# A decoder layer on one core: order of the routing's exponential, the LayerNorm statistics and the q/k split in the attention rounds

## The chip, the core and the metric

The kernel runs on 1 core of one Trainium2 chip. TensorE (PE) does matrix products into PSUM; VectorE (DVE), ScalarE (ACT) and GpSimd (POOL) work on SBUF, the first two on PSUM too; SyncE (SP) issues most transfers, ScalarE and GpSimd some. Each engine has a queue of its own that runs in order, and waits on semaphores where it needs another's result. The metric is the device time of one execution in microseconds, the median of several.

## What is computed

One decoder layer in f32 on 32 sequences of 128 tokens with 128 features, in three parts, each followed by a residual sum and a LayerNorm:

```python
x = layernorm(x + mamba2(x))                     # D_INNER 256, state 64, chunked scan
x = layernorm(x + cross_attention(x, ctx, ctx))  # 16 heads of 8, causal
x = layernorm(x + moe(x))                        # 8 experts of 512, 2 of them per token

def cross_attention(q, k, v):
    xq, xk, xv = proj(q, wq), proj(k, wk), proj(v, wv)
    scores = einsum('bhqd,bhkd->bhqk', xq, xk) / sqrt(8)
    probs = softmax(where(causal, scores, -inf))
    return einsum('bhqk,bhkd->bhqd', probs, xv) @ wo.T

def moe(x):
    w = softmax(x @ router_w.T)                  # the two largest per token are kept
    return sum(w[e] * ((silu(x @ gate[e].T) * (x @ up[e].T)) @ down[e].T) for e in kept)
```

## The kernel before

The order of the work on each engine is written out by hand, one function body per engine. There are three phases: the Mamba part (to about 185 us of the profiled execution), the attention with the routing of the tokens (to about 451 us), and the experts. At the end of the attention all engines pass a common point (`hand_over`), because the experts' weights take the place of the attention's tiles.

The attention goes by pairs of sequences, 16 of them, in rounds (`rounds_of_pairs`). A round n has two halves, j = 0 (the first half) and j = 1 (the second half); in each, every engine calls its own `half(n, p, turn, j, has)`, where p is the buffer of the pair (n modulo 2) and `has(k)` says whether pair n + k exists. A round is a software pipeline over five pairs:

- pair n + 2: `front_tr`, `front_qk` and `front_v` on TensorE turn its inputs and make q, k and v; ScalarE's `first_part` (L1088) rounds q and k to bf16, and VectorE's `split_qk` makes two further bf16 parts of the rest, so that three parts give q and k exactly enough. It has three steps: the remainder `qk_rest` (L1383), the middle part (L1385, a cast) and the third part (L1387). Each waits for the one before, by the semaphore `q_st`. When it stands at 3n + 3, SyncE's `spread` writes the parts to DRAM, and `restack` reads them back into `stack`, laid out by heads.
- the next half (pair n, j = 1, or pair n + 1, j = 0): TensorE makes its scores in four groups of four heads, `S_(0)` to `S_(3)` (mask product L826, then four products L829), into two PSUM banks in turn. VectorE's `reduce_max` (L1427) takes the row maxima of a group, and only then may TensorE overwrite the bank two groups later. `split_max` and `turn_max` (L837) turn the maxima, ScalarE copies them and sends them (`send_max`, L1175) into `stack`.
- pair n, half j: `scores_T` (L849, L852) makes the transposed scores in four groups, `T_(0)` to `T_(3)`, which already hold the maxima; ScalarE's `exps` (L1153) takes their exponentials.
- the half before: `values` (L865, L869), ScalarE's `invert` (two instructions), VectorE's `normalise` (L1443, writes `att`), TensorE's `out_proj` (L880), VectorE's `residual` (L1448, writes `xr`). Pair n - 1 is normalised in the second half: `ln_stats` (L1359 twice, a one-element memset as a spacer, L1362 twice), GpSimd's `ln_rstd`, and `ln_norm` (L1374).
- pair n - 2, the routing: `turn_x2` and `logits` on TensorE; on VectorE the chain `route_logits`, `route_top` (from L1465 on), `route_hot` (to L1478) at the end of the first half; `counts` on TensorE (L902 to L906), then `route_count` (L1483, L1485) on VectorE in the second half, and `route_rows` at its end, which sums the exponentials `ex` (L1493) that ScalarE makes (L1214). The slots go to GpSimd, which scatters the rows. ScalarE's `copy_row` (L1181, L1182) writes the rows of pair n - 1.

TensorE's order in a half is: S(0), `front_v` (second half), S(1), `counts` (second half), `values`, `turn_x2` (first half), S(2), S(3), `logits` (first half), T(0), T(1), `out_proj`, `front_tr` (first half), T(2), `turn_max`, T(3), `front_qk` (first half).

## Time and profile before

| | |
|---|---|
| median of 3 runs | 731.84 us (730.26 to 733.09) |
| the profiled execution | 733.58 us, its span 731.8 us |
| TensorE busy, share of the span | 638.9 us, 87% |
| VectorE busy | 459.0 us, 63% |
| ScalarE busy | 370.7 us, 51% |
| GpSimd busy | 285.9 us, 39% |
| mean granted clock of TensorE | 0.953 |

The profile is one execution. Busy times are those of the instructions; a share of the span is a mean over phases that differ. The median says what a change is worth, the profile's rows say where time is spent. Times of the trace count from the start of the span.

### The profile page before, as it was taken

The numbers are of one execution on the slowest core, as the hardware profiler recorded it, in microseconds if no ns is written. First come the engines' busy times: TensorE is split into PE (matmuls) and PEld (weight loads), VectorE is DVE, ScalarE is ACT, GpSimd is POOL, SyncE is SP. The second block draws the span as 40 slices with busy tenths as digits, with TensorE's granted clock in tenths as the row PEclk, the third lists the DMA queues.
The fourth block names the chain that finished last, engine by engine and source line by source line (L and its number), as shares of the span: only waits on it lengthen the run. The fifth ranks groups of instructions, "written<-read, shape, count | busy, mean of one in ns | idle before, by whom it ended". The sixth has DMA issues, their size and how long they took to land.

```text
span 731.8 us, 21100 instructions
## 1 busy us (share of the span) xinstructions
PE 638.9 (87%) x6511; PEld 549.7 (75%) x6558; DVE 459.0 (63%) x1633; ACT 370.7 (51%) x957; POOL 285.9 (39%) x453
## 2 busy tenths in 40 slices
PE   4999999998779899999999996789999999999920
PEld 4999999997557777777777775568888888888820
DVE  2557777777646877777887784744444444444535
ACT  2355555555234555565555553555555555555517
POOL 7157767674000223332322344213333333343333
PEclk9999999999689999999999998789999999999975
DMA  7999990002775555556555522711111111111145
GB/s 209 215 198 201 201 196 11 0 1 53 176 187 111 140 139 145 145 150 149 124 142 133 133 72 68 237 38 44 43 43 46 41 47 40 44 45 47 30 163 196
DMA packets 117835, 80.56 MB, mean 110 GB/s; under 512 B 43292, under 2 KB 106660, under 8 KB 117796
## 3 DMA queue, kind: packets, MB, share of 16 engines
q1 hardware_dynamic: 111204, 68.71, 42.3%
q0 software_dynamic: 4352, 8.99, 4.2%
q10 hardware_dynamic: 2240, 2.36, 0.9%
q8 instruction: 23, 0.38, 0.2%
q14 instruction: 16, 0.13, 0.1%
HBM read 40.06 MB, written 37.57 MB: 106 GB/s over the span
## 4 chain that ended last, share of the span: by engine, by line
PE 75%; DVE 8%; DMA 6%; issue 4%; ACT 3%; SPq 2%; POOL 0%; ACTq 0%; DVEq 0%
PE bank L999 14%; PE bank L1015 9%; PE bank L744 6%; PE bank L1006 5%; PE bank L849 4%; PE bank L852 3%; PE bank L829 3%; PE bank L725 3%; PE bank L826 3%; PE bank L865 2%; PE bank L869 2%; PE bank L770 2%; ACT f_o L1255 2%; DVE mx L1427 2%; PE bank L781 2%
## 5 line engine op out<-in xcount | busy, mean ns | idle before, releaser
L999 PE MATMUL bank<-w_all,xeh 128*128 x288 | 109.0, 420 | 0.0
L1427 DVE TENSOR_REDUCE mx<-bank 128x4 f32<-128x512 f32 x128 | 86.4, 685 | 35.4 <-PE bank L829 33.2
L327 POOL TENSOR_TENSOR spare_pool<-minus_half 1x1 f32<-1x1 f32 x88 | 16.2, 184 | 219.4 <-DVE y_out L1595 119.7
L1153 ACT ACTIVATE pT<-bank 128x512 f32<-128x512 f32 x128 | 72.3, 591 | 52.3 <-PE bank L852 52.3
L648 POOL DMA_INDIRECT parts<-y_out,part_i x72 | 70.8, 984 | 31.8 <-issue 30.4
L1015 PE MATMUL bank<-w_all,hT 128*128 x576 | 76.3, 275 | 0.9 <-DVE y_out L1595 0.9
L1015 PEld LDWEIGHTS bank<-w_all,hT 128*128 128x128 f32 x576 | 70.0, 192 | 1.3 <-issue 1.3
L628 POOL DMA_INDIRECT slots<-row,slot_i x64 | 62.7, 980 | 19.5 <-issue 19.2
L1588 DVE TENSOR_TENSOR hid<-sg,bank 128x512 f32<-128x512 f32 x72 | 49.5, 688 | 30.1 <-ACT sg L1242 27.1
L1247 ACT ACTIVATE hT<-bank 128x512 f32<-128x512 f32 x72 | 43.0, 597 | 40.8 <-PE bank L1006 40.8
L999 PEld LDWEIGHTS bank<-w_all,xeh 128*128 128x128 f32 x288 | 54.8, 190 | 11.5 <-issue 0.4
L829 PE MATMUL bank<-stack 72*128 72x128 bf16 x512 | 52.1, 226 | 7.7 <-DMA stack<-scr 3.4
L999 PE MATMUL bank<-w_all,xel 128*128 x144 | 56.9, 395 | 0.0
L829 PEld LDWEIGHTS bank<-stack 72*128 72x128 bf16 x512 | 41.4, 101 | 18.6 <-issue 2.8
L852 PEld LDWEIGHTS bank<-stack 74*128 74x128 bf16 x512 | 39.6, 97 | 15.6 <-issue 0.3
L1006 PEld LDWEIGHTS bank<-ident,hid 128*128 128x128 f32 x288 | 34.3, 140 | 22.1 <-issue 15.0
L1006 PE MATMUL bank<-ident,hid 128*128 128x128 f32 x288 | 44.0, 275 | 7.8 <-issue 7.8
L1235 ACT ACTIVATE xeh<-bank 128x128 fp32r<-128x128 f32 x72 | 20.0, 278 | 60.4 <-DVE y_out L1595 58.8
L852 PE MATMUL bank<-stack 74*128 74x128 bf16 x512 | 49.8, 219 | 0.2 <-issue 0.2
L849 PE MATMUL bank<-mask_k,ident_bf 128*128 128x512 bf16 x126 | 48.2, 383 | 0.6 <-DMA stack<-nm_T 0.6
L826 PE MATMUL bank<-mask_q,ident_bf 128*128 128x512 bf16 x84 | 34.1, 406 | 15.6 <-DVE mx L1427 10.4
L1594 DVE CAST part_i<-w_place 128x1 int32<-128x1 f32 x72 | 11.1, 154 | 54.5 <-PE bank L1015 54.5
(251 smaller groups left out, 1713.9 us busy)
## 6 DMA issues: line engine op xcount, KB each, us to landing
stack<-scr SPq DMA_DIRECT2D x192, 96.0 KB
slots<-pad_rows SPq DMA_DIRECT2D x8, 2145.0 KB, 28.6
xs_in<-slots SPq DMA_DIRECT2D x72, 65.0 KB, 1.8
y_in<-parts SPq DMA_DIRECT2D x16, 256.0 KB, 5.5
scr<-qk_part SPq DMA_DIRECT2D x16, 192.0 KB, 2.3
scr<-qk_part SPq DMA_DIRECT2D x32, 96.0 KB, 2.4
x_nat<-in_x_dram SPq DMA_DIRECT2D x8, 256.0 KB, 6.2
a_in<-x_nat SPq DMA_DIRECT2D x16, 128.0 KB
```

The lines of the kernel that those rows point to most:

```text
L628: nc.gpsimd.indirect_dma_start(out=slots, out_offset=bass.IndirectOffsetOnAxis(ap=slot_i[p][:, 2 * j + k:2 * j + k + 1], axis=0), in_=row[ ...
L648: nc.gpsimd.indirect_dma_start(out=parts, out_offset=bass.IndirectOffsetOnAxis(ap=part_i[q][:, 0:1], axis=0), in_=y_out[q][:, :], in_offse ...
L826: pe.matmul(b[:, :], ident_bf[:, :], mask_q[:, :, :], start=True, stop=False)
L829: last = pe.matmul(b[:, q * P:(q + 1) * P], stack[p][0][0:KROWS, j, h, :], stack[p][1][0:KROWS, j, h, :], start=False, stop=(q == HG - 1))
L849: pe.matmul(b[:, :], ident_bf[:, :], mask_k[:, :, :], start=True, stop=False)
L852: last = pe.matmul(b[:, q * P:(q + 1) * P], stack[p][1][:, j, h, :], stack[p][0][:, j, h, :], start=False, stop=(q == HG - 1))
L999: last = pe.matmul(b[:, :], xx[q][:, :], mine[:, w + part, :], start=(z_ == 0), stop=(z_ == 2))
L1006: last = pe.transpose(bank[3][:, c * P:(c + 1) * P], hid[q % 2][:, c * P:(c + 1) * P], ident[:, :])
L1015: last = pe.matmul(bank[4][:, 0:D], hT[q % 2][:, c * P:(c + 1) * P], mine[:, 0, c * P:(c + 1) * P], start=(c == 0), stop=(c == FC - 1))
L1153: nc.scalar.activation(pT[j][:, g, :], bank[4 + g % 2][:, :], ACT.Exp, scale=HD ** -0.5).then_inc(p_r, 1)
L1427: nc.vector.tensor_reduce(mx[j][:, HG * g:HG * g + HG], bank[2 + g % 2][:, :].rearrange("p (h k) -> p h k", h=HG), AX_X, ALU.max).then_inc ...
L1588: nc.vector.tensor_tensor(hid[q % 2][:, :], sg[q % 2][:, :], bank[2][:, :], ALU.mult).then_inc(m_hid, 1)
```

## The change

On VectorE, `ln_stats` of pair n - 1 moves from the second half (behind the first `reduce_max`) to the end of the first half, between the residual of the pair's second sequence and the routing's `route_top`. `split_qk` is split up: its first step stays in its place, the second `reduce_max` comes next, then its last step; the middle step becomes a ScalarE copy (`second_part`), which waits for the first step. The last step waits for ScalarE. On ScalarE the routing's exponential moves from the end of the second half to a place behind `copy_v`, ahead of `invert` and of the four `exps`; `second_part` stands behind it. The two pairs that are split in the Mamba phase keep the old order.

```diff
--- before.py
+++ after.py
@@ -318,6 +318,12 @@
             if not isinstance(v, int) or v > 0:
                 eng.wait_ge(s, v)
 
+        rest_of_qk = qk_rest[:, :, :].rearrange("p a (j s) -> p (a j) s", s=S)
+
+        def part_of_qk(p, i):
+
+            return qk_part[p][:, :, :, i, :].rearrange("p a j s -> p (a j) s")
+
         def wait_apart(eng, s, v, written=0):
 
 
@@ -1088,6 +1094,10 @@
                 nc.scalar.activation(qk_part[p][:, :, :, 0, :].rearrange("p a j s -> p (a j) s"),
                                      bank[1][:, :].rearrange("p (a s) -> p a s", s=S), ACT.Copy).then_inc(qa_r, 1)
 
+            def second_part(n, p, k):
+                act.wait_ge(q_st, 3 * n + 1)
+                nc.scalar.activation(part_of_qk(p, 1), rest_of_qk, ACT.Copy).then_inc(q_st, 1)
+
             for k, name in enumerate(("wq", "wk", "wv", "wo")):
                 act.wait_ge(s_wT, 4)
                 src, dst = bank[4][:, k * P:(k + 1) * P], wx_T[name][:, :]
@@ -1191,6 +1201,11 @@
                     first_part(*pair_at(n, p, turn, 2))
                 if j == 1 and has(1) and has(-1):
                     copy_v(n + 1, 1 - p)
+                if j == 1 and has(-2):
+                    act.wait_ge(rt, (n - 2) * RT + 5)
+                    nc.scalar.activation(ex[p][:, :, :], ex[p][:, :, :], ACT.Exp).then_inc(r_ex, 1)
+                if j == 1 and has(2) and has(0):
+                    second_part(*pair_at(n, p, turn, 2))
                 if bef:
                     invert(bn, bj)
                 if j == 0 and has(-2):
@@ -1209,9 +1224,6 @@
                     exps(n, j, 3)
                 if nxt:
                     send_max(nbuf[0], nbuf[1], 0 if j else 1)
-                if j == 1 and has(-2):
-                    act.wait_ge(rt, (n - 2) * RT + 5)
-                    nc.scalar.activation(ex[p][:, :, :], ex[p][:, :, :], ACT.Exp).then_inc(r_ex, 1)
                 if j == 1 and has(-1):
                     copy_row(*pair_at(n, p, turn, -1))
             act.wait_ge(c3, C2N)
@@ -1375,16 +1387,20 @@
                                                    r_ln[p][:, j:j + 1], ALU.subtract, ALU.mult)
                 last.then_inc(ln_d, 1)
 
-            def split_qk(n, p):
+            def split_rest(n, p):
                 dve.wait_ge(qa_r, n + 1)
                 qk = bank[1][:, :].rearrange("p (a s) -> p a s", s=S)
-                part = [qk_part[p][:, :, :, i, :].rearrange("p a j s -> p (a j) s") for i in range(NPART)]
-                rest = qk_rest[:, :, :].rearrange("p a (j s) -> p (a j) s", s=S)
-                nc.vector.tensor_tensor(rest, qk, part[0], ALU.subtract).then_inc(q_st, 1)
+                nc.vector.tensor_tensor(rest_of_qk, qk, part_of_qk(p, 0), ALU.subtract).then_inc(q_st, 1)
+
+            def split_last(n, p):
+                dve.wait_ge(q_st, 3 * n + 2)
+                nc.vector.tensor_tensor(part_of_qk(p, 2), rest_of_qk, part_of_qk(p, 1), ALU.subtract).then_inc(q_st, 1)
+
+            def split_qk(n, p):
+                split_rest(n, p)
                 dve.wait_ge(q_st, 3 * n + 1)
-                nc.vector.tensor_copy(part[1], rest).then_inc(q_st, 1)
-                dve.wait_ge(q_st, 3 * n + 2)
-                nc.vector.tensor_tensor(part[2], rest, part[1], ALU.subtract).then_inc(q_st, 1)
+                nc.vector.tensor_copy(part_of_qk(p, 1), rest_of_qk).then_inc(q_st, 1)
+                split_last(n, p)
 
             gate_bc(0, 0)
             gate_x(0, 0)
@@ -1503,14 +1519,14 @@
                 nxt, bef = has(1 if j else 0), has(0 if j else -1)
                 if nxt:
                     reduce_max(np_, nj, 0)
-                if j == 1 and has(-1):
-                    ln_stats(n - 1, 1 - p, NPAIR)
                 if j == 1 and has(-2):
                     route_count(n - 2, p)
                 if j == 1 and has(2) and has(0):
-                    split_qk(n + 2, p)
+                    split_rest(n + 2, p)
                 if nxt:
                     reduce_max(np_, nj, 1)
+                if j == 1 and has(2) and has(0):
+                    split_last(n + 2, p)
                 if j == 1 and has(-1):
                     ln_norm(n - 1, 1 - p, NPAIR)
                 if nxt:
@@ -1525,6 +1541,8 @@
                     split_max(np_, nj)
                 if bef:
                     residual(bn, bp, bj)
+                if j == 0 and has(-1):
+                    ln_stats(n - 1, 1 - p, NPAIR)
                 if j == 1 and has(-2):
                     route_rows(*pair_at(n, p, turn, -2))
                 if j == 0 and has(-2):
```

## Rows read from the trace of the kernel before

**Rows 1.** Waits from 200 to 460 us: who waited for whom, us, times, longest.

```profile
PE bank L826 <- DVE mx L1427: 10.4, 13, 0.8
...
DVE esum L1493 <- ACT ex L1214: 20.4, 14, 1.9
...
PE bank L826 <- DMA stack<-scr: 5.1, 2, 4.7
```

**Rows 2.** Windows, second and first half: us; PE, PEld, DVE, ACT, POOL busy; clock; DMA.

```profile
313.60:321.60 8.00, 6.92 (x115) 5.29 (x115) 6.74 (x22) 3.40 (x10) 0.94 (x3) 1.00 0.48 113
321.60:329.60 8.00, 7.84 (x121) 6.47 (x122) 5.69 (x26) 5.35 (x16) 4.09 (x5) 1.00 0.65 169
```

**Rows 3.** Timeline, second half: start, us, engine, line, operation, [idle before].

```profile
314.27 0.69 DVE L1427 TENSOR_REDUCE mx<-bank 128x4 f32<-128x512 f32 x1 [0.76 <-PE bank L829]
...
314.88 0.48 DVE L1359 BATCH_NORM_STATS2 stats<-xr 128x6 f32<-128x128 f32 x2
...
315.12 0.17 PE L906 MATMUL bank<-both,ones_b 128*128 128x8 bf16 x1
...
315.56 0.14 DVE L1483 TENSOR_TENSOR pos<-bank,base 128x16 f32<-128x16 f32 x1
...
316.02 0.69 DVE L1383 TENSOR_TENSOR qk_rest<-bank,qk_part 128x512 f32<-128x512 f32 x1
...
316.75 0.43 DVE L1385 CAST qk_part<-qk_rest 128x512 bf16<-128x512 f32 x1
...
317.20 0.69 DVE L1387 TENSOR_TENSOR qk_part<-qk_rest,qk_part 128x512 bf16<-128x512 f32 x1
...
317.81 0.68 DVE L1427 TENSOR_REDUCE mx<-bank 128x4 f32<-128x512 f32 x1
...
318.42 0.59 DVE L1374 TENSOR_SCALAR x_nat<-xr,mv,r_ln 128x128 f32 x2
...
318.56 0.39 PE L826 MATMUL bank<-mask_q,ident_bf 128*128 128x512 bf16 x1 [0.84 <-DVE mx L1427]
...
319.53 0.28 DVE L1443 TENSOR_TENSOR att<-bank,inv 128x128 f32<-128x128 f32 x1
```

**Rows 4.** Timeline of VectorE, the first half that follows, and the next maximum.

```profile
325.51 0.69 DVE L1427 TENSOR_REDUCE mx<-bank 128x4 f32<-128x512 f32 x1 [0.29 <-PE bank L829]
...
329.41 0.17 DVE L1478 TENSOR_TENSOR both<-hot 128x16 bf16<-128x16 f32 x1
...
330.31 0.69 DVE L1427 TENSOR_REDUCE mx<-bank 128x4 f32<-128x512 f32 x1 [0.72 <-PE bank L829]
```

**Rows 5.** Groups of ScalarE by form: busy us, mean ns of one, idle before.

```profile
L1088 ACT ACTIVATE qk_part<-bank 128x512 bf16<-128x512 f32 x16 | 9.5, 596 | 5.5 <-PE bank L708 5.5
...
L1198 ACT ACTIVATE x2T<-bank 128x256 f32<-128x256 f32 x16 | 5.9, 368 | 0.0
...
L1181 ACT ACTIVATE row<-x_nat 128x256 f32 x20 | 8.2, 410 | 0.5
```

**Rows 6.** Timeline: a send of maxima, and two TensorE waits for transfers.

```profile
264.90 0.65 ACTq L1175 DMA_DIRECT2D stack<-nm_T  x1
...
271.12 0.10 PEld L849 LDWEIGHTS bank<-mask_k,ident_bf 128*128 128x128 bf16 x1 [0.21 <-DMA stack<-nm_T]
...
424.17 0.39 PE L826 MATMUL bank<-mask_q,ident_bf 128*128 128x512 bf16 x1 [0.39 <-DMA stack<-scr]
```

**Rows 7.** Timeline of the last rounds and behind the hand-over.

```profile
438.75 0.18 PE L902 MATMUL bank<-both,before 128*128 128x8 bf16 x1 [1.11 <-DVE both L1478]
...
444.24 0.17 DVE L1493 TENSOR_REDUCE esum<-ex 128x2 f32<-128x16 f32 x1 [1.13 <-ACT ex L1214]
...
453.45 0.42 ACT L1181 ACTIVATE row<-x_nat 128x256 f32<-128x256 f32 x1 [3.20 <-DMA slots<-row,slot_i]
```

**Rows 8.** Windows, around the clock's lower level and the last rounds.

```profile
215.10:222.00 6.90, 5.71 (x73) 4.90 (x78) 4.13 (x12) 0.45 (x2) 0.92 (x2) 0.51 0.49 105
...
438.70:450.70 12.00, 8.28 (x172) 6.76 (x174) 5.82 (x35) 4.65 (x15) 5.24 (x9) 1.00 0.08 24
```

## Prediction, written before the result was known

> **What bounds the kernel now.** I read the list of waits for the stretch in which the edited code runs, then the windows of one round's two halves, then the timeline of that round on VectorE and TensorE.
>
> The waits come first because they say which idle time belongs to the engine that matters [rows 1]. TensorE waited 10.4 us in 13 places for VectorE's row maximum, 0.8 us at most. VectorE waited 20.4 us in 14 places for ScalarE's routing exponential; that is the larger number, but it is VectorE's.
>
> The windows show where TensorE has room [rows 2]: in a second half it is busy 6.92 of 8.00 us, in a first half 7.84 of 8.00 us. In a first half almost nothing can be won. The idle time to be had lies in the second half.
>
> The timeline shows which wait ends last there [rows 3]. TensorE's fourth score group (318.56) waited 0.84 us for the maximum of the second group, which VectorE began only at 317.81. Between the first maximum (314.27) and that one VectorE runs the statistics, the count and the three steps of the q/k split. The split belongs to pairs n + 2, so this wait exists in rounds 0 to 13; it is full-sized in the twelve that also route (n = 2 to 13). 12 x 0.84 = 10.1 us, and the rest of the 10.4 us is the thirteenth. So 10.1 us, 1.4% of the time, is all that these edits can take out of the rounds. The exponential's 20.4 us are not on this path: VectorE waits for it at the end of the second half and is afterwards early again, since its third maximum of the first half waits for TensorE (0.29 us at 325.51) [rows 4].
>
> **Part 1: the statistics move to the end of the first half.** They cost VectorE from 314.88 to 315.56, 0.68 us [rows 3]. In the first half they stand between the residual and `route_top`, so everything from there to the last routing step (329.41) comes 0.68 us later, and behind it the first maximum of the second half (330.31). That maximum waited 0.72 us for TensorE [rows 4]. So the move is hidden by this idle time with 0.04 us to spare. Where the cover is gone, the first maximum slips; it ends 0.69 us after its start, and the next instruction, the count, cannot start before TensorE's counting products, which end at 315.29, 1.02 us after the maximum's start [rows 3]. So another 0.3 us would still cost nothing. The same bound says what the move gives: the count starts at about 315.33 instead of 315.56, only 0.23 us of the 0.68. The remaining links of the routing chain wait on ScalarE or TensorE later and have slack. POOL gets the statistics earlier; its reciprocal root was not waited for in these rounds.
>
> **Part 2: the split is broken up.** Times from the first maximum's start (314.27 in the row, called 0). Before [rows 3]: remainder at 1.75, cast (0.43 us) at 2.48, third part at 2.93, second maximum at 3.54, normalising at 4.15, attention product at 5.26.
> After: the remainder keeps its 0.46 us from the count, so it starts at 1.06 + 0.46 = 1.52 and ends at 2.21. The second maximum follows at the pace of like instructions (0.61 us from start to start), at 2.13, and ends at 2.81. TensorE reaches the fourth score group at 318.56 - 0.84 - 314.27 = 3.45, so its wait of 0.84 us is gone, with 0.6 us to spare.
> The third part now waits for ScalarE's middle step. The trace has no ScalarE copy of 128x512 out of SBUF. Below, it is the same write out of PSUM, 0.597 us; above, two of the 128x256 SBUF copies, 0.82 us; in between, the PSUM step with the 0.04 us that SBUF adds in the 128x256 pair (0.410 against 0.368), 0.64 us [rows 5]. I take 0.65. ScalarE is otherwise free: behind it in the queue stands the inversion of the sums, which waits for TensorE anyway. With 0.1 us at each hand-over (an estimate, from gaps like that of 0.07 us between the maximum's end, 318.49, and TensorE at 318.56), the third part starts at 2.21 + 0.1 + 0.65 + 0.1 = 3.06. VectorE stands idle for 0.3 us before it. Then normalising at 3.67 and the attention product at 3.67 + (5.26 - 4.15) = 4.78, 0.48 us earlier than before.
> The output projection waits for this product, and behind it stand two more score groups. So TensorE waits 0.84 us less at the fourth group and about 0.36 us more at the projection: a round wins 0.48 us, with the ends of ScalarE's price 0.53 and 0.31. The twelve rounds win 5.8 us, with the ends 6.4 and 3.7.
> On ScalarE's price the Trainium skill ("VectorE: DVE Perf Modes", the section on the TRN2 errata) has 224 + 512 cycles at 1.2 GHz for such a copy, 0.61 us, an estimate by that page; the round would win 0.52 us by it. The same skill ("ScalarE: Activation LUTs", its rules for kernel authors) advises against plain arithmetic on ScalarE, and the rows agree on the price: 0.65 against 0.43 us.
>
> **Part 3: the exponential goes first.** It costs 0.22 us and runs where ScalarE was idle; its input comes from the routing chain, now 0.68 us later but still ahead of the second half. VectorE's 20.4 us of waits go. What becomes early is the row write and the scatters, by 1.1 to 1.9 us; no TensorE wait of a steady round ends on them, so I cost it at nothing there.
>
> **What takes back.** (a) The transfers. The split ends at 3.75 instead of 3.62, while rounds get shorter by 0.48 us, so the transfers of the split parts have 0.6 us less. In one round (424.17) TensorE already waits 0.39 us for them. The row maxima that ScalarE sends at 264.90 held TensorE at 271.12 for 0.21 us [rows 6]; there TensorE will arrive 0.84 us earlier. Where a transfer decides, nothing is won. Two rounds are seen in the rows; I take four, 4 x 0.48 = 1.9 us lost (ends: none, and eleven of twelve, 5.3).
> (b) Pair 15. After the last first half with scores, TensorE stands waiting for the end of the routing chain (1.11 us at 438.75) [rows 7]; with the statistics in front this is 0.68 us more, and the chain of the last pair follows from it: 0.7 us lost.
> (c) The hand-over to the experts comes another 0.68 us later, since the last statistics now stand before it. But what follows waits for a scatter until 453.45, and that scatter's slots were late by VectorE's wait of 1.13 us at 444.24 [rows 7]. Between 0 and 1.13 comes back; I take 1.13 - 0.68 = 0.4 us won.
>
> **The sum.** 5.8 - 1.9 - 0.7 + 0.4 = 3.6 us. The profiled execution took 733.58 us (span 731.8), 0.24% above the median of 731.84. 3.6 / 733.58 = 0.49%, so the median becomes 728.3.
>
> **Rivals.**
> A, the forecast: 728.3, its own range 727 to 730. For it: each step has a row.
> B, no more transfers bind than do now, and ScalarE is at its lower price: 6.4 x 11 / 12 - 0.3 = 5.6 us, 726.2. For it: steady transfers had time to spare. Against it: the transfers of a pair now start relatively later. The most that the rows allow, all 10.1 us, would be 721.7, but VectorE's chain doesn't reach that.
> C, transfers become the limit of most rounds: ScalarE's small send of the maxima gets in among the restacking transfers, which now end at the very moment of the send. With two of twelve rounds winning: 1.0 - 0.3 = 0.7 us, 731.1. For it: the 6.2 us that the send of 264.90 took. The Trainium skill ("DMA: Bandwidth & Descriptors", on issuing engines that are not separate queues) says that transfers issued from different engines interleave on the same sixteen; the late landing agrees, 6.2 us for 8 KB, but one row doesn't show what it met.
> D, slower: the longer wait ahead of pair 15 makes TensorE's clock fall earlier. From 215.1 to 222.0 it stood at its lower level (1.2 GHz, 0.51 in the row), at the time of the longest wait of TensorE for the transfers, 4.7 us [rows 1, 8]; from 438.7 to 450.7 it was at the upper level, with 8.28 us of busy time in 12 us [rows 8]. It decides if an idle time between 1.1 us, which was harmless, and 1.8 us tips it. At the lower level for half of that stretch it costs 4.1 us: 728.3 + 4.1 = 732.4; for all of it 8.3: 736.6. Against it: 0.84 us in each round never did it.
> That nothing happens needs the fourth group's wait to remain; the second maximum would have to be 0.6 us later than worked out. I fold this into C.
>
> **The chances.** A 0.50, B 0.22, C 0.18, D 0.10. The likeliest gives 728.3. The range has to reach down past B and up past C: 725.0 to 732.2. It leaves out the upper part of D and what might lie beyond B, under 2 in 10. The measurement can tell about 0.5% from no change, that is 728.2 and 735.5. Faster than that are B and nearly half of A: 0.22 + 0.23 = 0.45. Slower is the dear half of D: 0.05. The rest, 0.50, is within.
>
> **What the profile will show.** Right: no wait of the score mask's product for the row maximum in a round, and none of the exponentials' sum for ScalarE; VectorE waiting some 0.3 us for ScalarE's middle step, which takes about 0.65 us; the output projection waiting about 0.36 us for the attention product; rounds 0.48 us shorter; TensorE's wait for the routing chain near 438 longer by 0.7 us. Wrong: if the middle step takes over 0.9 us, if the first maximum of the second half is late by more than 0.3 us, if more transfers show as what ends TensorE's waits, or if the granted clock changes in another stretch than now.

## The result and the profile after

The change makes the kernel faster, by more than was forecast: 722.33 us median of six runs against 731.35 for the kernel before beside them, a ratio of 0.9877 with a 95% interval of [0.9844, 0.9911]. Two later comparisons of the unaltered changed kernel gave 0.9916 [0.9890, 0.9941] and 0.9927 [0.9901, 0.9954]. The mean of the three is 0.9907, 6.8 us; the forecast of 728.3 is 0.9951, 3.6 us. One run of the changed kernel (730.96 us), whose mean granted clock was 0.906 where the other five had 0.956 to 0.964, is left out of the ratio; without it the median is 722.09. The profiled execution took 719.82 us (span 718.0).

The line numbers have moved: L826 is now L832, L829 L835, L880 L886, L902 L908, L1198 L1213, L1427 L1443, L1443 L1459, L1493 L1509. The waits from 200 to 460 us, which answer to [rows 1] (us in total, times, longest):

```profile
ACT qk_part L1099 <- DVE qk_rest L1393: 15.7, 14, 1.2
...
PE bank L832 <- DMA stack<-scr: 4.5, 4, 3.7
...
PE bank L908 <- DVE both L1494: 2.5, 2, 1.6
...
PE bank L886 <- DVE att L1459: 2.1, 7, 0.3
```

TensorE's 10.4 us at the mask product for the row maximum are gone, and so are the 20.4 us of VectorE for the exponential. (The product behind it, L835, still shows 1.8 us in 11 places of 0.2 us at most; the same product had 2.9 us in 18 places before.) In their place TensorE waits 2.1 us for the attention product (L886 <- L1459). ScalarE's 15.7 us cost nothing: it is early for a step that used to be VectorE's.

The two halves of one round, which answer to [rows 2]: 15.34 us instead of 16.00, and TensorE is busy 7.40 of 8.00 us in the second half (6.92 before).

```profile
307.67:315.67 8.00, 7.40 (x121) 5.73 (x122) 6.93 (x23) 4.77 (x12) 0.02 (x1) 1.00 0.51 118
315.67:323.01 7.34, 7.29 (x116) 6.09 (x116) 5.19 (x25) 4.57 (x14) 4.93 (x7) 1.00 0.67 188
```

The second half on the timeline, which answers to [rows 3]:

```profile
308.34 0.69 DVE L1443 TENSOR_REDUCE mx<-bank 128x4 f32<-128x512 f32 x1
...
309.35 0.17 DVE L1499 TENSOR_TENSOR pos<-bank,base 128x16 f32<-128x16 f32 x1 [0.31 <-PE bank L912]
...
309.85 0.69 DVE L1393 TENSOR_TENSOR qk_rest<-bank,qk_part 128x512 f32<-128x512 f32 x1
...
310.46 0.68 DVE L1443 TENSOR_REDUCE mx<-bank 128x4 f32<-128x512 f32 x1
...
310.57 0.63 ACT L1099 ACTIVATE qk_part<-qk_rest 128x512 bf16<-128x512 f32 x1 [1.22 <-DVE qk_rest L1393]
...
311.24 0.69 DVE L1397 TENSOR_TENSOR qk_part<-qk_rest,qk_part 128x512 bf16<-128x512 f32 x1
...
311.58 0.38 PE L832 MATMUL bank<-mask_q,ident_bf 128*128 128x512 bf16 x1
...
311.85 0.60 DVE L1386 TENSOR_SCALAR x_nat<-xr,mv,r_ln 128x128 f32 x2
...
312.96 0.28 DVE L1459 TENSOR_TENSOR att<-bank,inv 128x128 f32<-128x128 f32 x1
...
313.37 0.48 PE L886 MATMUL bank<-wo_T,att 128*128 128x128 f32 x2 [0.30 <-DVE att L1459]
```

The fourth score group (311.58) has no wait; the projection (313.37) has one of 0.30 us. From the first maximum's start the attention product comes at 312.96 - 308.34 = 4.62 us, against 5.26 before. ScalarE starts 0.03 us after the remainder ends (309.85 + 0.69 = 310.54), takes 0.63 us, and VectorE goes on 0.04 us after that.

The first half that follows on VectorE, which answers to [rows 4]:

```profile
321.23 0.48 DVE L1371 BATCH_NORM_STATS2 stats<-xr 128x6 f32<-128x128 f32 x2
...
323.40 0.17 DVE L1494 TENSOR_TENSOR both<-hot 128x16 bf16<-128x16 f32 x1
323.74 0.69 DVE L1443 TENSOR_REDUCE mx<-bank 128x4 f32<-128x512 f32 x1 [0.16 <-DVE both L1494]
```

The statistics stand in the idle time that was there: the first maximum no longer waits for TensorE. Of its 0.72 us 0.16 are left, and the profile puts those down to VectorE's own last routing step.

A round over the whole stretch is read from the remainder step, once in each round from n = 2 to n = 13 (first and last start). Before, then after:

```profile
L1383 DVE TENSOR_TENSOR qk_rest<-bank,qk_part x12: 690/690/692, 236.4 to 411.5; 128x512 f32<-128x512 f32 x12
```

```profile
L1393 DVE TENSOR_TENSOR qk_rest<-bank,qk_part x12: 690/692/693, 233.2 to 401.9; 128x512 f32<-128x512 f32 x12
```

Eleven rounds took 175.1 us and take 168.7, that is 15.92 and 15.34 each. The other profiles of the same kernels give 16.01 before, and 15.32 and 15.25 after: a gain of 0.58 to 0.76 us for each round, where 0.48 was forecast. Round 2 also begins 3.2 us earlier; the experiments come back to that.

These means hold the rounds in which TensorE waits for a transfer. Where it doesn't, rounds settle to two lengths that take turns. The remainder step in the rounds n = 8, 9 and 10, before and after:

```profile
332.06 0.69 DVE L1383 TENSOR_TENSOR qk_rest<-bank,qk_part 128x512 f32<-128x512 f32 x1
...
347.88 0.69 DVE L1383 TENSOR_TENSOR qk_rest<-bank,qk_part 128x512 f32<-128x512 f32 x1
...
363.87 0.69 DVE L1383 TENSOR_TENSOR qk_rest<-bank,qk_part 128x512 f32<-128x512 f32 x1
```

```profile
325.14 0.69 DVE L1393 TENSOR_TENSOR qk_rest<-bank,qk_part 128x512 f32<-128x512 f32 x1
...
340.35 0.69 DVE L1393 TENSOR_TENSOR qk_rest<-bank,qk_part 128x512 f32<-128x512 f32 x1
...
355.63 0.69 DVE L1393 TENSOR_TENSOR qk_rest<-bank,qk_part 128x512 f32<-128x512 f32 x1
```

That is 15.82 and 15.99 us before, 15.21 and 15.28 after. The other profiles of the two kernels repeat these lengths to 0.02 us in most of their later rounds, so the settled gain is 0.66 us a round.

Behind the rounds, which answers to [rows 7]:

```profile
429.17 0.18 PE L908 MATMUL bank<-both,before 128*128 128x8 bf16 x1 [1.56 <-DVE both L1494]
...
441.11 0.19 PE L908 MATMUL bank<-both,before 128*128 128x8 bf16 x1 [2.70 <-DVEq L311]
...
443.06 0.42 ACT L1191 ACTIVATE row<-x_nat 128x256 f32<-128x256 f32 x1 [1.75 <-DVE x_nat L1386]
```

TensorE waits 0.45 us longer for pair 15's routing (1.56 against 1.11), and 0.62 us longer at the hand-over itself (2.70 us at 441.11, against 2.08 before):

```profile
450.06 0.18 PE L902 MATMUL bank<-both,before 128*128 128x8 bf16 x1 [2.08 <-DVEq L311]
```

The hand-over's row no longer waits for a scatter (3.20 us) but for the normalised rows (1.75 us).

### The profile page after: what moved, and what is told of

It reads as the page before. It is cut to its first block, busy times and chain, and to the rows that moved or that the text cites. A ratio compares the mean times of both kernels' runs of the same rounds, so it can differ in the third digit from the quotient of the medians.

```text
span 718.0 us, 21100 instructions
## 1 busy us (share of the span) xinstructions
PE 633.0 (88%) x6511; PEld 545.1 (76%) x6558; DVE 454.9 (63%) x1619; ACT 378.8 (53%) x971; POOL 285.4 (40%) x453
## 3 DMA queue, kind: packets, MB, share of 16 engines
q1 hardware_dynamic: 111204, 68.71, 42.8%
## 4 chain that ended last, share of the span: by engine, by line
PE 70%; DMA 8%; SPq 6%; DVE 6%; ACT 4%; issue 4%; ACTq 0%; POOL 0%; DVEq 0%; POOLq 0%
PE bank L1005 14%; PE bank L1021 9%; PE bank L750 6%; PE bank L1012 5%; PE bank L731 3%; PE bank L835 3%; PE bank L871 2%; PE bank L855 2%; SPq L449 2%; DMA stack<-scr 2%; PE bank L858 2%; PE bank L875 2%; DMA scr<-qk_part 2%; PE bank L776 2%; ACT f_o L1267 2%
## 5 line engine op out<-in xcount | busy, mean ns | idle before, releaser
L1443 DVE TENSOR_REDUCE mx<-bank 128x4 f32<-128x512 f32 x128 | 86.5, 686 | 46.8 <-PE bank L835 45.6
L835 PE MATMUL bank<-stack 72*128 72x128 bf16 x512 | 51.9, 225 | 8.0 <-DMA stack<-scr 3.9
L835 PEld LDWEIGHTS bank<-stack 72*128 72x128 bf16 x512 | 41.3, 101 | 18.2 <-issue 2.5
L1254 ACT ACTIVATE sg<-bank 128x512 f32<-128x512 f32 x72 | 42.6, 592 | 2.4 <-PE bank L1005 2.2
```

Source lines behind the costliest of these rows:

```text
L835: last = pe.matmul(b[:, q * P:(q + 1) * P], stack[p][0][0:KROWS, j, h, :], stack[p][1][0:KROWS, j, h, :], start=False, stop=(q == HG - 1))
L1443: nc.vector.tensor_reduce(mx[j][:, HG * g:HG * g + HG], bank[2 + g % 2][:, :].rearrange("p (h k) -> p h k", h=HG), AX_X, ALU.max).then_inc ...
```

## The experiments

Two theories at first. R, "the rounds": statistics and split shorten TensorE's waits in each round and add up, the exponential does nothing. E, "the ends": the earlier exponential makes the end some 3 us shorter, and the rounds give little. Later expectations name rivals of their own. Four kernels at a time share a chip and its runs of the kernel before: p1, p2, p3 and a_again; b_again, o1, f1 and d1; u1, u2, u3 and f2; c_again, g1, v1 and v3. "Round" is the mean from n = 2 to n = 13; "settled" are the two lengths that recur from n = 6 on in rounds without a wait for transfers, and their mean (the rounds ahead of that are shorter in most kernels); the waits are TensorE's from 240 to 400 us, in us, for the second maximum at the fourth group (mx), the attention product (att) and the transfers of the split (scr).

| kernel | ratio to before, 95% | round | settled | mx | att | scr |
|---|---|---|---|---|---|---|
| before | 1 | 15.92 | 15.82, 16.00: 15.91 | 8.4 | - | - |
| b_again (before) | 0.9992 [0.9967, 1.0018] | 16.01 | 15.82, 16.01: 15.91 | 8.5 | - | 1.0 |
| after | 0.9877 [0.9844, 0.9911] | 15.34 | 15.22, 15.28: 15.25 | - | 1.8 | 0.5 |
| a_again (after) | 0.9916 [0.9890, 0.9941] | 15.32 | 15.22, 15.29: 15.25 | - | 2.7 | 0.6 |
| c_again (after) | 0.9927 [0.9901, 0.9954] | 15.25 | 15.22, 15.28: 15.25 | - | 2.3 | - |
| p1_stats | 0.9952 [0.9925, 0.9979] | 15.69 | 15.62, 15.81: 15.71 | 6.3 | - | - |
| p2_exp | 0.9990 [0.9972, 1.0009] | 15.85 | 15.83, 15.89: 15.86 | 8.5 | - | - |
| p3_split | 0.9943 [0.9921, 0.9965] | 15.46 | 15.43, 15.56: 15.50 | - | 4.9 | - |
| u1_no_stats | 0.9938 [0.9907, 0.9969] | 15.50 | 15.42, 15.49: 15.45 | - | 4.5 | 0.7 |
| u2_no_exp | 0.9916 [0.9882, 0.9950] | 15.24 | 15.22, 15.35: 15.29 | - | 2.5 | - |
| u3_no_split | 0.9951 [0.9922, 0.9979] | 15.63 | 15.61, 15.68: 15.65 | 6.3 | - | - |
| o1_mid_vector | 0.9977 [0.9951, 1.0003] | 15.61 | 15.49, 15.56: 15.52 | - | 4.8 | 0.7 |
| f1_norm_late | 0.9929 [0.9900, 0.9958] | 15.35 | 15.22, 15.29: 15.25 | - | - | 1.0 |
| f2_norm_first | 0.9933 [0.9904, 0.9962] | 15.24 | 15.02, 15.09: 15.05 | - | - | 0.5 |
| d1_last_late | 1.0201 [1.0159, 1.0243] | 16.79 | none | - | - | 9.8 |
| g1_peeled | 0.9908 [0.9874, 0.9942] | 15.30 | 15.22, 15.28: 15.25 | - | 2.1 | 0.4 |
| v1_norm_first_but_last | 0.9958 [0.9927, 0.9990] | 15.51 | 15.02, 15.09: 15.05 | - | - | 3.6 |
| v3_old_start | 0.9953 [0.9927, 0.9978] | 15.64 | 15.22, 15.29: 15.25 | 0.8 | 2.7 | 3.0 |

### One part alone, and one part undone

p1_stats is the kernel before with the statistics moved:

```diff
-                if j == 1 and has(-1):
-                    ln_stats(n - 1, 1 - p, NPAIR)
...
+                if j == 0 and has(-1):
+                    ln_stats(n - 1, 1 - p, NPAIR)
```

> The kernel before, with the statistics alone moved to the end of the first half. Theory R (the gain is TensorE's wait for the second maximum, round by round): the count starts 0.23 us earlier, so TensorE's wait at the fourth score group falls from 0.84 to about 0.6 us in twelve rounds, 2.8 us; 0.5 us go at pair 15 and some at the hand-over, where no earlier scatter helps: 729 to 730 us against 731.4, ratio 0.998. Theory E (a good part of the gain comes behind the rounds, from the routing being done earlier, in every execution): nothing at the end, since the exponential is where it was: ratio 0.997 to 0.999 too. VectorE still waits some 20 us for the exponential in both.

p2_exp is the kernel before with ScalarE's block of the exponential behind `copy_v` instead of behind `send_max`:

> The kernel before, with the routing's exponential alone moved ahead in ScalarE's second half. Theory R: VectorE's 20.4 us of waits for it go, TensorE's 10.4 us for the second maximum stay as they are, and the rounds keep their length; the scatter of pair 13 lands earlier, under 1 us: ratio 0.999 to 1.000. Theory E: the scatters come more than 1 us earlier, the last rows are turned earlier and the experts' weights are turned with less idle time and at the upper clock: 3 us, ratio 0.996.

p3_split is the kernel after with statistics and exponential at their old places:

> The kernel before, with the split alone opened up: second maximum behind its first step, middle step on ScalarE; statistics and exponential where they were. Theory R: the second maximum starts 2.35 instead of 3.54 us after the first, TensorE's 0.84 us at the fourth group go and some 0.45 us of them come back at the output projection; 0.4 us in each of twelve rounds, 4.8 us: ratio 0.993 to 0.995. Theory E: the same in the rounds, nothing at the end. If the ScalarE copy were the cost, the middle step would show 0.65 us or more and VectorE would wait for it.

a_again is the kernel after:

> The changed kernel once more, for a second profile. Both: ratio 0.985 to 0.991. Theory R: the rounds from pair n = 2 to n = 13 again win 6.4 us against the profile of before, while the wait ahead of the second round (3.7 us then, 4.7 before) and the stretch in which the weights are turned (granted clock 0.94 from 451 to 478, 0.69 before) come out otherwise. Theory E: the end is again about 3 us shorter, and the granted clock while the weights are turned is again above 0.9.

And the other way round, the kernel after with one part undone: u1_no_stats (statistics back), u2_no_exp (exponential back), u3_no_split (`split_qk` in one piece on VectorE):

```diff
-                    split_rest(n + 2, p)
+                    split_qk(n + 2, p)
...
-                if j == 1 and has(2) and has(0):
-                    split_last(n + 2, p)
```

> The change without the move of the statistics (they stand at the head of VectorE's second half again); the split and the exponential stay changed. Theory R (each part shortens TensorE's wait in the rounds): a round of 15.45 to 15.50 us against 15.34 with the whole change, that is 1.5 to 2 us over 12 rounds, ratio to before 0.992 to 0.995. Theory E (the earlier exponential shortens the end by 3 us, the statistics are worth nothing): a round as with the whole change, ratio 0.988 to 0.991. VectorE waits before the first maximum again nowhere, and the projection's wait for the normalised rows is longer by up to 0.2 us.

> The change without the move of the exponential (it stands behind ScalarE's copies of the second half again, and so behind the middle step of the split too). Theory R: the sum over the rows of exponentials waits again, 1.3 us or more in each round, but VectorE has that much time over before TensorE needs it: a round of 15.3 to 15.4 us, ratio to before 0.988 to 0.992, as with the whole change. Theory E: the end is 3 us longer than with the whole change, ratio 0.994 to 0.996. A third way, W: with the first maximum no longer waiting, the wait of the sum is now on VectorE's chain and the round grows by what is left of it, to 15.5 to 15.7 us, ratio 0.993 to 0.996.

> The change without the move of the split's middle step (all three steps on VectorE in one piece again); statistics and exponential stay changed. Theory R: a round of 15.65 to 15.75 us, fourth-group waits of TensorE for the second maximum back at some 0.6 us in each round, ratio to before 0.994 to 0.997. Theory E: ratio 0.990 to 0.992.

Waits of p1_stats, of p3_split and of u2_no_exp from 240 to 400 us, in this order:

```profile
DVE esum L1493 <- ACT ex L1214: 14.7, 10, 1.7
PE bank L826 <- DVE mx L1427: 6.3, 10, 0.6
```

```profile
DVE esum L1509 <- ACT ex L1226: 13.5, 10, 1.4
...
PE bank L886 <- DVE att L1459: 4.9, 10, 0.5
```

```profile
DVE esum L1509 <- ACT ex L1226: 13.5, 10, 1.4
...
PE bank L886 <- DVE att L1459: 2.5, 9, 0.3
```

What each part is worth in a round is the difference of two settled lengths. The statistics: 0.20 (alone), 0.21 (u2 against p3) and 0.20 (u1 against after), where 0.23 was forecast. The split: 0.41 (alone), 0.42 (u2 against p1) and 0.40 (u3 against after). The exponential: 0.05 (alone), 0.05 (p3 against u1), 0.06 (p1 against u3) and 0.04 (u2 against after). The three add up to the 0.66 us of the whole. By the means, which hold the waits for transfers too, the same differences scatter by more (the split 0.46, 0.45 and 0.29), and repeats of one kernel differ by 0.09.

u2 settles the exponential: VectorE waits 13.5 us for it again, and the kernel can't be told from the changed one by its time. The largest wait of VectorE is worth 0.04 to 0.06 us of a round, some 0.6 us in twelve; the rest was paid out of VectorE's own spare time. R's round lengths came within 0.07 us of what was expected in each of these kernels. Not every ratio did: p1's 0.9952 lies below what either theory gave (0.997 to 0.999), though its interval reaches up to 0.9979, and a_again's 0.9916 just above its 0.985 to 0.991. E falls: with the exponential early and nothing else (p2) the time stays, 0.9990, and in a_again the end was not shorter: behind the transposition of the last rows it takes 277.2 us, against 277.4 and 276.8 in the two profiles of before. W, that the wait would now count, falls too (15.5 to 15.7 expected, 15.24 measured). The parts behave as one chain: p1 leaves 6.3 us of the wait for the maximum, p3 turns it into 4.9 us for the attention product, both together leave 1.8 to 2.7 us.

### Order or engine

o1_mid_vector keeps the new order but leaves the middle step on VectorE, between the second maximum and the third part:

```diff
-                if j == 1 and has(2) and has(0):
-                    second_part(*pair_at(n, p, turn, 2))
...
                     reduce_max(np_, nj, 1)
                 if j == 1 and has(2) and has(0):
+                    split_mid(n + 2, p)
                     split_last(n + 2, p)
```

> The changed kernel with the middle step of the split back on VectorE (second maximum, then middle step, then third part): what ScalarE contributes. By the rows of the changed kernel the attention product would start 4.9 instead of 4.6 us after the first maximum, so rounds are 0.3 us longer than in the changed kernel and 0.3 us shorter than before: against before 3.5 us, ratio 0.995, against 0.988 to 0.992 for the changed kernel. The rival, that the place of the second maximum alone does it, has the ratio of the changed kernel. A wait of TensorE for the attention product of 0.6 us in each round would show the first, none the second.

The mean round is 15.61, as long as with the split in one piece (u3, 15.63); but o1 had 1.3 us of waits for transfers in it, and u3 none. By the settled lengths the reordering alone wins 0.13 us (15.65 to 15.52), and for the most part moves TensorE's wait, from the fourth group (6.3 us in u3) to the projection (4.8 us in o1). The further 0.27 us (15.52 to 15.25) come from taking 0.43 us of work off VectorE, though ScalarE needs 0.63 for it. o1's whole time does not show its shorter rounds: its ratio of 0.9977 can't be told from 1, where 0.995 was expected. In its profile TensorE waits 2.94 us for transfers near the last pair (417.5), and its clock is at 0.52 from 418.0 to 421.4.

f1_norm_late puts the normalisation behind the attention product, f2_norm_first puts it ahead of the third part, into VectorE's idle time before ScalarE is done. f1 is:

```diff
-                if j == 1 and has(-1):
-                    ln_norm(n - 1, 1 - p, NPAIR)
                 if nxt:
                     reduce_max(np_, nj, 2)
                 if bef:
                     normalise(bn, bj)
+                if j == 1 and has(-1):
+                    ln_norm(n - 1, 1 - p, NPAIR)
```

> The changed kernel with the normalising of pair n - 1 (two instructions, 0.6 us) moved behind the attention product. The product then starts 4.1 instead of 4.6 us after the first maximum, and TensorE's wait for it (0.3 us in about ten rounds, 2.1 to 3.0 us in the two profiles) goes. If VectorE's chain is still what sets the round: 2 to 3 us faster than the changed kernel, ratio to before 0.984 to 0.988. If TensorE is the limit already: the same as the changed kernel.

> The change with the normalisation's last step ahead of the split's third step on VectorE, so that the third part of the split ends some 0.6 us later, while the normalised attention rows end where they did. With the whole change the slower of the two restacking transfers lands between 0.5 us after and 0.7 us before TensorE's fourth group would take it; with the third part 1.35 us later it was 1.4 us late in each round. Theory T (the transfers are next in line, with a margin of a few tenths): a round of 15.6 to 16.0 us, fourth-group waits of 0.3 to 0.7 us that the transfers end, ratio to before 0.994 to 1.002. Theory V (the transfers have room for 0.6 us): a round of 15.3 to 15.4 us, ratio 0.988 to 0.992.

In both the wait at the projection is gone. f1 wins nothing by it (settled 15.25 as in the changed kernel): TensorE then waits for the split of the maxima, which VectorE now reaches later.

```profile
PE bank L843 <- DVE nm_part L1452: 4.1, 9, 0.5
```

f2's settled round is the shortest (15.05, 0.20 us less than the changed kernel's), though its third part came 1.72 us after the remainder (312.94 - 311.22) instead of 1.39, 0.33 us later and not the 0.6 that was expected. V holds in the rounds, whose mean of 15.24 holds 1.4 us of waits for transfers, and T near the end:

```profile
416.92 0.61 PE L832 MATMUL bank<-mask_q,ident_bf 128*128 128x512 bf16 x1 [2.54 <-DMA stack<-scr]
```

```profile
417.00:423.00 6.00, 6.00 (x79) 5.12 (x83) 2.24 (x6) 0.55 (x3) 0.00 (x0) 0.50 0.29 57
```

After a wait of 2.54 us for pair 15's transfers TensorE is granted 0.50, the 1.2 GHz level. From the last split to the transposition of the last rows f2 takes 47.1 us, the changed kernel 42.1; that is more than the shorter rounds had won.

### How near the transfers are

d1_last_late puts the third part behind the attention product, 1.35 us later:

```diff
-                if j == 1 and has(2) and has(0):
-                    split_last(n + 2, p)
...
                 if bef:
                     normalise(bn, bj)
+                if j == 1 and has(2) and has(0):
+                    split_last(n + 2, p)
```

> The changed kernel with the third part of the split moved behind the attention product: the transfers of the parts start 1.3 us later, while VectorE's product comes 0.6 us earlier. It tells whether the transfers limit the rounds. If, as forecast, they have 0.6 us to spare at most, TensorE waits for them at the first score group of most second halves and rounds get longer by 0.5 us or more than the changed kernel's: ratio 0.995 to 1.0. If they have more than 1.3 us to spare, it wins like the kernel with the late normalising: ratio 0.984 to 0.990.

> The kernel before once more, for a second profile of it. Theory R: rounds of 15.9 us from n = 2 to n = 13 as in the first profile, with 0.84 us of wait at the fourth score group in each, but the second round's wait for the transfers (4.7 us in the first profile) and the low clock around it come out shorter, as in four of the five other kernels; ratio 0.998 to 1.002. If those 4.7 us belong to the old order, they are there again.

b_again has TensorE's long wait ahead of round 2 again, 4.91 us, and the clock around it again at its lower level for 6.8 us, so that part of R missed. The old order isn't the reason either: c_again, with the edits, waits 4.75 us there.

The waits of d1_last_late from 240 to 400 us:

```profile
PE bank L832 <- DMA stack<-scr: 9.8, 10, 2.4
```

TensorE now waits for the transfers in every round, and the ratio of 1.0201 is worse than either expectation. The mean round is 16.79, 1.45 us more than in the changed kernel; six of the eleven are between 15.84 and 16.25 us, 0.6 to 1.0 more than the settled length, and the other five reach from 16.8 to 18.5. That is the mechanism of the forecast's term (a) and of rival C, and it exists. The changed kernel stays on the near side of it. (It is the first score group of a second half that takes the transfers; f2's expectation names the fourth.) One more comparison asked whether the loss at the end hangs on the order in the last round that splits. g1_peeled writes rounds 12 and 13 out behind the loop, v1_norm_first_but_last is that with f2's order in all rounds but n = 13:

```diff
+                before_it = not (isinstance(n, int) and n == NPAIR - 3)
+                if j == 1 and has(-1) and before_it:
+                    ln_norm(n - 1, 1 - p, NPAIR)
                 if j == 1 and has(2) and has(0):
                     split_last(n + 2, p)
-                if j == 1 and has(-1):
+                if j == 1 and has(-1) and not before_it:
                     ln_norm(n - 1, 1 - p, NPAIR)
```

> The changed kernel once more, unaltered, for the comparison. A round of 15.3 to 15.35 us, ratio to before 0.988 to 0.993.

> The changed kernel with the last turn of the loop over rounds (rounds 12 and 13) written out behind the loop instead of in it; the order of the work is the same. It is the base for the next kernel. Same as the changed kernel within 0.3%, unless the longer instruction stream itself costs time; a round of 15.3 to 15.4 us.

> The peeled kernel with the normalisation ahead of the split's third part in every round but the last one that splits (n = 13). Theory L (the later third part costs time only where the transfers of pair 15 are next): rounds of 15.24 to 15.3 us, no wait of 1 us or more for the transfers near the last pair, no low clock before the hand-over, 1 us less than the peeled kernel, ratio to before 0.987 to 0.991. Theory S (the loss near the end comes from somewhere else, from the shorter rounds for instance): the wait of 2 to 3 us and the low clock are there again, ratio 0.992 to 0.996.

L missed: v1 is no faster than g1, although its settled round is 0.20 us shorter. It waits for transfers in other rounds (1.10, 1.01 and 1.52 us at 248, 264 and 281), and near the end 1.53 us at 403 and 0.77 us at 418. And c_again, the changed kernel itself, shows the wait near the end too, here with the clock kept:

```profile
416.32 0.39 PE L832 MATMUL bank<-mask_q,ident_bf 128*128 128x512 bf16 x1 [2.08 <-DMA stack<-scr]
```

```profile
416.30:423.00 6.70, 6.68 (x117) 5.34 (x118) 4.65 (x15) 2.59 (x8) 0.00 (x0) 1.00 0.26 48
```

So it isn't the last round's order. Nor is it the split's new order alone: p2_exp, which splits as the kernel before does, waits in the same place:

```profile
422.35 0.39 PE L826 MATMUL bank<-mask_q,ident_bf 128*128 128x512 bf16 x1 [2.33 <-DMA stack<-scr]
```

The transfers land late in one place or another, and the place differs between profiles of one kernel (246, 384 and 414 us in the first of the changed kernel, 322 in the second, 416 in the third). Why they do is open. None of the variants beats the changed kernel by more than the intervals can tell.

### The start

v3_old_start keeps the old order in the rounds up to n = 3, that is, in all that runs before round 2, and in rounds 2 and 3:

```diff
+                late = not isinstance(n, int) or n >= 4
...
-                    split_rest(n + 2, p)
+                    (split_rest if late else split_qk)(n + 2, p)
```

and likewise for the statistics, the exponential and the middle step.

> The changed kernel with all three edits undone in the rounds up to n = 3 that are written out ahead of the loop; in the loop (n = 4 to 13) and behind it the change is kept. Theory X (the edits make the start faster): round 2 begins at 235 to 237 us as before, ratio to before 0.993 to 0.996, that is 10 rounds x 0.6 us = 6 us or less. Theory Y (the start varies by itself, by when the second pair's transfers land): round 2 begins anywhere between 230 and 237 us, ratio 0.990 to 0.993.

Its round 2 begins at 233.5 us, c_again's at 234.6, with the edits. p2_exp, whose instructions up to there are those of the kernel before, begins it at 233.4, against 236.4 and 235.6 in the two profiles of before; it is already ahead where round 0's fourth group starts, and has the same long wait. First the kernel before, then p2_exp:

```profile
201.25 0.39 PE L826 MATMUL bank<-mask_q,ident_bf 128*128 128x512 bf16 x1 [0.29 <-DVE mx L1427]
216.07 0.61 PE L826 MATMUL bank<-mask_q,ident_bf 128*128 128x512 bf16 x1 [4.73 <-DMA stack<-scr]
```

```profile
198.96 0.39 PE L826 MATMUL bank<-mask_q,ident_bf 128*128 128x512 bf16 x1 [0.30 <-DVE mx L1427]
214.01 0.61 PE L826 MATMUL bank<-mask_q,ident_bf 128*128 128x512 bf16 x1 [4.82 <-DMA stack<-scr]
```

So 2 to 3 us of the start come and go without any edit, as Y has it. The profiles of before have late starts, and part of the 13.8 us between the two profiled executions is that: 3.2 us lie ahead of round 2, 7.2 from there to the transposition of the last rows, and 3.4 behind it, in the experts, where no edit is. Those too come and go: this last stretch takes 277.4 and 276.8 us in the two profiles of before, 274.0, 277.2 and 274.4 in the three of the changed kernel, and 274.5 to 277.6 in the others. The granted clock from 451 to 478 us was 0.69 and 0.75 before, 0.94, 0.81 and 0.94 after. v3's ratio, 0.9953, is nearer to X; its loop showed 3.0 us of waits for transfers in two places, which neither theory had. How much of its ratio is the two old rounds is not settled.

## Why the prediction was wrong

The mechanism was right in all three parts; sizes were off, and the range ended above the result.

**The rounds, 0.48 us each: mis-sized, 0.66 settled (0.58 to 0.76 by the means).** The wait at the fourth group went as forecast: 8.4 us in 10 rounds are gone, 0.84 each. The new wait at the projection was put at 0.36 us and came to 1.8 to 2.7 us in ten rounds, 0.18 to 0.27. The step that failed is the price of the hand-overs between VectorE and ScalarE: 0.1 us each by estimate, 0.03 and 0.04 in the rows (0.034 and 0.032 as means over twelve rounds). ScalarE's step was right (0.65 against 0.63). So the third part started at 311.24 - 308.34 = 2.90 and not 3.06, and the attention product at 4.62 and not 4.78; of the 0.16 us the hand-overs are 0.13. With 0.16 us taken from 0.36, a round wins 0.64 and twelve win 7.7 us instead of 5.8. The 0.02 that remain to 0.66 can be the exponential's, which part 3 put at nothing and the settled rounds put at 0.04 to 0.06. The estimate of 0.1 came from a row with 0.07 us, rounded up, and had no lower end; the ends of the round, 0.31 and 0.53, came from ScalarE's price alone and left 0.64 out. The rows of the kernel before had a nearer case: the split's own steps, each waiting by the same semaphore for the one before it on VectorE, stand 0.04 and 0.02 us apart [rows 3] (0.034 and 0.035 as means). Going to another engine cost no more than that.

**(a) The transfers, 1.9 us: the mechanism is real, place and count were wrong.** The forecast let four steady rounds win nothing. In the three profiles of the changed kernel TensorE's waits for them behind round 1 add up to 0.8, 0.6 and 2.1 us, in one to three places, and the largest stands near the last pair. But the two profiles of before have 0.4 and 1.0 us of such waits as well, so by these profiles the change added about half a us on average, not 1.9. d1_last_late shows what C would have been.

**(b) Pair 15, 0.7 us: 0.45**, by the wait of 1.56 against 1.11 us.

**(c) The hand-over, 0.4 us won:** the scatter no longer decides there, as worked out. From the last split to the transposition of the last rows it takes 42.1 and 42.0 us against 42.9 and 42.8 before, 0.8 us less, with (b) and round 13's own gain taken in, but 43.9 in c_again, which had waited for transfers.

**The sum.** From round 2's remainder step to the transposition of the last rows, a stretch that holds every term, the two profiles of before take 218.1 and 218.9 us, the three of the changed kernel 210.9, 210.5 and 211.6: 6.4 to 8.4 us less, where 3.6 was forecast. The three comparisons say 5.3 to 9.0 for the whole kernel, with a start and an end that vary by 3 us each. Twelve rounds at 0.66 make 7.9 us, so of the 3.2 us between the forecast's 3.6 and the mean of 6.8 the rounds are 2.1, and the rest is for the most part what (a) did not take.

**Rivals.** B is the nearest, and still short (726.2): it cleared the transfers, but kept the hand-overs. C and D did not happen in the changed kernel. What D feared, a longer wait that brings the clock down ahead of the end, came in variants, in f2_norm_first by the transfers, and in f1_norm_late right behind the wait for pair 15's routing that D named:

```profile
429.47 0.19 PE L908 MATMUL bank<-both,before 128*128 128x8 bf16 x1 [1.57 <-DVE both L1494]
```

```profile
429.60:432.70 3.10, 3.10 (x64) 2.87 (x66) 0.34 (x2) 0.00 (x0) 0.00 (x0) 0.50 0.03 6
```

In o1_mid_vector, v1_norm_first_but_last and d1_last_late, too, the clock is at its lower level behind that wait of 1.56 us. In the three profiles of the changed kernel the same wait left it at 1.00 (429.17 to 432.60 in the first). So a wait of that size goes either way, and the rows that the forecast had could not tell which. Part 1 was right: of a gap of 0.72 us 0.16 were left, and the statistics won 0.20 of the 0.23. Part 3 put the exponential at nothing; it is 0.04 to 0.06 us a round.

**Page and row.** The Trainium skill ("VectorE: DVE Perf Modes", the section on the TRN2 errata) gave 0.61 us for ScalarE's step; the trace has 0.63. Its advice in "ScalarE: Activation LUTs" (rules for kernel authors) against plain arithmetic on ScalarE names relu, max, min, add and mul, and not a copy. Taken over to this copy it is borne out on the price, 0.63 against 0.43 us, and not on the choice: o1_mid_vector, which keeps the copy on VectorE, is 0.27 us slower in each settled round, since VectorE was the engine that TensorE waited for.

## What to carry to other kernels

Ask of a wait whose engine it belongs to: VectorE's 20 us for the exponential were worth some 0.6, TensorE's 10 us for the maximum some 7. Where TensorE waits for one engine's chain, reordering that chain for the most part moves the wait to the next product (0.13 us a round won here), and taking work off it shortens the round (0.27), even at a dearer price elsewhere. Compare rounds that have settled before comparing means: here the means hid 0.1 to 0.2 us a round behind waits that come and go. An estimated price needs a lower end as much as an upper one; here two hand-overs at 0.1 us instead of 0.035 cost the forecast 1.6 of the 2 us that its rounds lack.

## What the runs showed of the hardware

A step passed from VectorE to ScalarE and back lost 0.03 and 0.04 us on the way, no more than two steps on VectorE that wait for each other by the same semaphore (0.034 and 0.035 us before). ScalarE copies 128x512 f32 from SBUF to bf16 in 0.63 us, against 0.60 out of PSUM. The transfers of the split parts have a sharp edge: with the third part 0.33 us later the settled rounds were none the longer, 1.35 us later TensorE waited for them in every round and the mean round grew by 1.45. A wait of 2.54 us (f2_norm_first) was followed by a granted clock of 0.50; waits of 2.08 us (c_again) and 2.33 us (p2_exp) in the same place were not. In another place 1.57 us was (f1_norm_late) and 1.56 us was not (after). What decides between them was not tried.
